# Layer norms of a vision tower: variance over all partitions, reciprocal root by logarithm and exponential on ScalarE

## The chip, the cores and the metric

One Trainium2 chip, one of its cores. The metric is the device time of one launch in microseconds (us), as the median of several runs. Before the change three runs gave 2570.67, 2575.01 and 2576.96 us.

## What is computed

The input is 16 images of 128 patches of 192 numbers. A first stage makes tokens, a class token is put in front of each image (129 tokens, 2064 in all), and then come eight residual blocks of the form `h = h + block(layernorm(h))`. The one piece that the change touches is the norm:

```python
def _layernorm(x, axis=-1, eps=1e-05):
    m = jnp.mean(x, axis=axis, keepdims=True)
    v = jnp.var(x, axis=axis, keepdims=True)
    return (x - m) / jnp.sqrt(v + eps)

h = h + _L0_attn_ref(_layernorm(h, axis=-1), ...)     # linear attention
h = h + _L0_ffn_ref(_layernorm(h, axis=-1), ...)      # grouped experts
h = h + _L1_attn_ref(_layernorm(h, axis=-1), ...)     # Mamba in both directions; a second norm (eps 1e-12) inside
h = h + _L1_ffn_ref(_layernorm(h, axis=-1), ...)      # quantised MLP
h = h + _L2_attn_ref(_layernorm(h, axis=-1), ...)     # group attention
h = h + _L2_ffn_ref(_layernorm(h, axis=-1), ...)      # shared experts
h = h + _L3_attn_ref(_layernorm(h, axis=-1), ...)     # collaborative attention
h = h + _L3_ffn_ref(_layernorm(h, axis=-1), ...)      # gelu experts
```

## The kernel before

`h` and its normed copy `xn` stay in SBUF, channels on the partitions: 96 partitions by 2 halves by 2064 tokens (`HALF` is 96). The stages follow one another. Each stage is a block of five instruction streams, one for each engine, which meet only at semaphores; between two blocks all engines meet. A semaphore wait that is written ahead of an instruction holds everything behind it on its engine.

The function `layer_norm` (line 83) runs six times: before linear attention (`linattn_norm`), before Mamba (`mamba_norm`), on Mamba's output (`mamba_out_norm`), before the quantised MLP (`quant_norm`), before group attention (`groupattn_norm`) and before collaborative attention (`collab_norm`). The norms ahead of the three expert stages are part of the stage `route` and are not touched; `route` takes a root by ScalarE at L886.

One norm goes over six tiles of 344 tokens. For tile t:

- GpSimd adds the two channel halves (`add`, L136); TensorE multiplies by a 96x96 matrix of 1/192, which leaves the mean on all 96 partitions (`mean`, L156); VectorE subtracts it (`centre`, L212, into one of four buffers).
- ScalarE squares (`square`, L195); GpSimd adds the halves of the squares (L145).
- `variance` (L164): four small products, with 86 tokens of the squares as weights and one column of the averaging matrix as data. The variance comes out with tokens on the partitions, 86x4.
- ScalarE takes the root (L203, 86x4), VectorE the reciprocal (L228, 86x4).
- `spread` (L173): four products with the identity bring the reciprocal roots back to 96 partitions x 344 tokens; VectorE multiplies (`scale`, L218).

The order is written out by hand. TensorE's is mean(t+2), variance(t), spread(t-1). ScalarE's is square(t+1), then the root of t. VectorE's is centre(t+2), reciprocal(t), scale(t-1). A function of ScalarE needs its table; a table load is an instruction of its own on ScalarE's stream (`ACT_TABLE_LOAD` in the profile), put in by the compiler where the function's table is not the one that is loaded.

Mamba's stage uses ScalarE for Exp (L2083, L2139, L2143, L2175), Square (L2147), Ln (L2087, L2152) and Silu (L2156, L2160), and the code there waits on plain semaphores in the same way.

Of the kernel before, what the change touches and what calls it, by code (L numbers as in the profile page):

```python
# [16 lines left out]
ACT = mybir.ActivationFunctionType  # L17
# [9 lines left out]
HALF = D // 2  # L27
T = ITEMS * N
TILE = 344
TILES = T // TILE  # L30
assert TILES * TILE == T
RT = 86
# [50 lines left out]
def layer_norm(nc, dram, h, xn, name, prefetch=None, epsilon=1e-5):  # L83

    PER = TILE // RT
    with Stage(nc, name) as st:
        averager = st.sb("averager", [HALF, HALF])
        ident = st.sb("ident", [RT, RT])
        eps = st.sb("eps", [RT, 1])
        added = st.sb("added", [HALF, T])
        centred = st.sb("centred", [HALF, 4, 2, TILE])
        squared = st.sb("squared", [HALF, 2, 2, TILE])  # L100
        squares = st.sb("squares", [HALF, 2, TILE])
        std = st.sb("std", [RT, TILES, PER])
        rstd = st.sb("rstd", [RT, TILES, PER])
        mean_ps = st.ps("mean", [HALF, 2, 512])
        var_ps = st.ps("var", [RT, 2, 512])
        wide_ps = st.ps("wide", [HALF, 2, 512])
        loaded = st.sem("loaded")
        consts = st.sem("consts")
        added_ready = st.sem("added_ready")
        squares_ready = st.sem("squares_ready")  # L110
        mean_ready = st.sem("mean_ready")
        centred_ready = st.sem("centred_ready")
        squared_ready = st.sem("squared_ready")
        var_ready = st.sem("var_ready")
        std_ready = st.sem("std_ready")
        rstd_ready = st.sem("rstd_ready")
        wide_ready = st.sem("wide_ready")
        xn_ready = st.sem("xn_ready")

        def cols(t):  # L120
            return slice(t * TILE, (t + 1) * TILE)

        with st.block() as block:
            @block.sync
            def _(sp):
                sp.dma_start(ident[:], dram["ident"][0:RT, 0:RT]).then_inc(loaded, 16)
                if prefetch:
                    prefetch(sp)

            @block.gpsimd  # L130
            def _(pool):
                pool.memset(averager[:], 1.0 / D).then_inc(consts, 1)
                pool.memset(eps[:], epsilon).then_inc(consts, 1)

                def add(t):
                    pool.tensor_tensor(added[:, cols(t)], h[:, 0, cols(t)], h[:, 1, cols(t)],  # L136
                                       ALU.add).then_inc(added_ready, 1)

                for t in range(3):
                    add(t)  # L140
                for t in range(TILES):
                    pool.wait_ge(squared_ready, t + 1)
                    if t >= 2:
                        pool.wait_ge(var_ready, t - 1)
                    pool.tensor_tensor(squares[:, t % 2, :], squared[:, t % 2, 0, :], squared[:, t % 2, 1, :],  # L145
                                       ALU.add).then_inc(squares_ready, 1)
                    if t + 3 < TILES:
                        add(t + 3)

            @block.tensor  # L150
            def _(pe):
                def mean(t):
                    if t >= 2:
                        pe.wait_ge(centred_ready, t - 1)
                    pe.wait_ge(added_ready, t + 1)
                    pe.matmul(mean_ps[:, t % 2, 0:TILE], averager[:], added[:, cols(t)],  # L156
                              start=True, stop=True).then_inc(mean_ready, 1)

                def variance(t):
                    pe.wait_ge(squares_ready, t + 1)  # L160
                    if t >= 2:
                        pe.wait_ge(std_ready, t - 1)
                    for c in range(PER):
                        mm = pe.matmul(var_ps[:, t % 2, c:c + 1], squares[:, t % 2, c * RT:(c + 1) * RT],  # L164
                                       averager[:, 0:1], start=True, stop=True)
                    mm.then_inc(var_ready, 1)

                def spread(t):
                    pe.wait_ge(rstd_ready, t + 1)
                    if t >= 2:  # L170
                        pe.wait_ge(xn_ready, t - 1)
                    for c in range(PER):
                        mm = pe.matmul(wide_ps[:, t % 2, c * RT:(c + 1) * RT],  # L173
                                       rstd[:, t, c:c + 1].broadcast_to([RT, HALF]), ident[:], start=True, stop=True)
                    mm.then_inc(wide_ready, 1)

                pe.wait_ge(consts, 2)
                mean(0)
                mean(1)
                pe.wait_ge(loaded, 16)  # L180
                for t in range(TILES):
                    if t + 2 < TILES:
                        mean(t + 2)
                    variance(t)
                    if t:
                        spread(t - 1)
                spread(TILES - 1)

            @block.scalar
            def _(act):  # L190
                def square(t):
                    act.wait_ge(centred_ready, t + 1)
                    if t >= 2:
                        act.wait_ge(squares_ready, t - 1)
                    act.activation(squared[:, t % 2], centred[:, t % 4], ACT.Square).then_inc(squared_ready, 1)  # L195

                act.wait_ge(consts, 2)
                square(0)
                for t in range(TILES):
                    if t + 1 < TILES:  # L200
                        square(t + 1)
                    act.wait_ge(var_ready, t + 1)
                    act.activation(std[:, t], var_ps[:, t % 2, 0:PER], ACT.Sqrt, bias=eps[:]).then_inc(std_ready, 1)  # L203

            @block.vector
            def _(dve):
                def centre(t):
                    dve.wait_ge(mean_ready, t + 1)
                    if t >= 4:
                        dve.wait_ge(squared_ready, t - 3)  # L210
                        dve.wait_ge(xn_ready, t - 3)
                    dve.tensor_tensor(centred[:, t % 4], h[:, :, cols(t)],  # L212
                                      mean_ps[:, t % 2, 0:TILE].unsqueeze(1).broadcast_to([HALF, 2, TILE]),
                                      ALU.subtract).then_inc(centred_ready, 1)

                def scale(t):
                    dve.wait_ge(wide_ready, t + 1)
                    dve.tensor_tensor(xn[:, :, cols(t)], centred[:, t % 4],  # L218
                                      wide_ps[:, t % 2, 0:TILE].unsqueeze(1).broadcast_to([HALF, 2, TILE]),
                                      ALU.mult).then_inc(xn_ready, 1)  # L220

                centre(0)
                centre(1)
                for t in range(TILES):
                    if t + 2 < TILES:
                        centre(t + 2)
                    dve.wait_ge(std_ready, t + 1)
                    dve.reciprocal(rstd[:, t], std[:, t]).then_inc(rstd_ready, 1)  # L228
                    if t:
                        scale(t - 1)  # L230
                scale(TILES - 1)


CUT = ((0, 65), (65, 64))
# [251 lines left out]
def linear_attention(nc, dram, h, xn):  # L486
# [9 lines left out]
    with Stage(nc, "linattn") as st:  # L496
# [15 lines left out]
        def loads(sp):  # L512
# [3 lines left out]
            sp.dma_start(mask[:], dram["head_mask"]).then_inc(loaded, 16)  # L516

        layer_norm(nc, dram, h, xn, "linattn_norm", loads)
        k_v_ps = st.ps("k_v_ps", [65, 2, 512])
        kv_bank = st.ps("kv_ps", [HALF, 512])  # L520
# [924 lines left out]
def ungated_blocks(nc, h, name, E, k, HID, act_fn, up, down, weights, x_tok, home, xs, z, ident, scattered, scatter):  # L1445
# [4 lines left out]
    BANKS = 2  # L1450
    PER = U // BANKS
    HIDS = 3
# [2061 lines left out]
```

## Time and profile before

| | before |
|---|---|
| median of three runs | 2575.01 us |
| lowest and highest run | 2570.67 and 2576.96 us |
| span of the profiled execution, first to last instruction | 2570.0 us |
| TensorE clock granted, mean over the span | 0.862 |
| TensorE busy (matmul) | 2131.3 us |
| VectorE busy | 1474.4 us |
| ScalarE busy | 1049.4 us |
| GpSimd busy | 1166.1 us |

The profiled execution has its span as its own time; no other time of it is listed. Busy time is summed over the whole span, over stages with different limits. PE is TensorE, PEld its weight loads, DVE VectorE, ACT ScalarE, POOL GpSimd. A granted clock of 0.50 is the lower of the two levels (1.2 GHz), 1.00 the upper (2.4 GHz).

### The profile page before, as it was taken

How to read it: one execution, taken by the hardware profiler on the slowest of the kernel's cores; microseconds unless marked ns; L12 is line 12 of the kernel's file. 1: busy time of each engine (PE TensorE's matmuls, PEld its weight loads, DVE VectorE, ACT ScalarE, POOL GpSimd, SP SyncE). 2: the span in 40 equal slices, each digit the busy share in tenths (PEclk: the TensorE clock that was granted, in tenths of full speed). 3: DMA queues.
4: the chain of work that ended last, by engine and by line, in shares of the span. 5: the costliest groups of instructions: out<-in, count | busy, mean ns of one | idle time of the engine just before them, and what ended most of it. 6: DMA issues, size and time to landing. Idle time of an engine off the chain costs nothing. (4 is left out here: it accounts for less than half of the span.)

```text
span 2570.0 us, 32435 instructions
## 1 busy us (share of the span) xinstructions
PE 2131.3 (83%) x10456; PEld 1529.1 (60%) x10456; DVE 1474.4 (57%) x2450; ACT 1049.4 (41%) x2353; POOL 1166.1 (45%) x918
## 2 busy tenths in 40 slices
PE   7897619957999999999877689889996999935996
PEld 5565317735556555565535468745674657725995
DVE  6466404444999999999995645451244236651222
ACT  3213103316888888888863433221121113411221
POOL 1200455541898988989974320031143135423221
PEclk9696759956999999999997579879895979957997
DMA  7003123350111111111110000040122000061112
GB/s 275 11 1 83 45 74 104 103 144 34 39 45 51 50 51 42 43 51 50 51 33 26 1 12 2 16 110 12 35 75 66 1 1 1 1 172 61 37 37 82
DMA packets 74280, 136.71 MB, mean 53 GB/s; under 512 B 13817, under 2 KB 61064, under 8 KB 69189
## 3 DMA queue, kind: packets, MB, share of 16 engines
q1 hardware_dynamic: 60038, 109.12, 14.2%
q0 software_dynamic: 14080, 25.53, 2.9%
q8 instruction: 90, 1.47, 0.2%
q14 instruction: 72, 0.59, 0.1%
HBM read 91.36 MB, written 46.28 MB: 54 GB/s over the span
## 5 line engine op out<-in xcount | busy, mean ns | idle before, releaser
L1969 POOL TENSOR_TENSOR mamba_seen<-mamba_state,mamba_c_all 128x774 f32<-128x774 f32 x256 | 440.9, 1740 | 84.9 <-DVE mamba_state L2266 81.3
L2266 DVE TENSOR_TENSOR_SCAN mamba_state<-mamba_decay,mamba_inject_ps 128x774 f32<-128x774 f32 x256 | 450.0, 1758 | 1.9 <-ACT mamba_decay L2175 1.9
L2049 PE MATMUL mamba_y_ps<-mamba_seen,bimamba_ident 128*128 128x387 f32 x1024 | 376.2, 489 | 1.7 <-POOL mamba_seen L1969 1.5
L2175 ACT ACTIVATE mamba_decay<-mamba_dt,mamba_A 128x256 f32<-128x256 f32 x768 | 329.6, 499 | 10.6 <-DVE mamba_state L2266 9.0
L2252 DVE TENSOR_TENSOR mamba_inject_ps<-mamba_dtu,mamba_b_ps 128x774 f32<-128x774 f32 x256 | 248.1, 969 | 22.7 <-PE mamba_b_ps L2035 13.5
L2049 PEld LDWEIGHTS mamba_y_ps<-mamba_seen,bimamba_ident 128*128 128x128 f32 x1024 | 176.5, 192 | 86.6 <-POOL mamba_seen L1969 4.2
L2964 POOL TENSOR_TENSOR collab_keys<-collab_k_all,collab_mixing 108x1548 f32<-108x1548 f32 (+1 forms) x32 | 89.8, 2827 | 142.6 <-POOLq L67 83.9
L2035 PE MATMUL mamba_b_ps<-mamba_parts,bimamba_sel 128*128 128x258 bf16 x256 | 72.0, 281 | 61.7 <-DVE mamba_inject_ps L2252 58.2
L1509 POOL DMA_INDIRECT geluexp_z<-geluexp_mlp_sent_rows,geluexp_mlp_rows x40 | 53.0, 1326 | 151.7 <-DVE geluexp_mlp_sent_rows L1606 147.3
L1534 PE MATMUL geluexp_mlp_hid_ps<-geluexp_mlp_xt,geluexp_mlp_held 96*128 96x128 f32 x960 | 116.3, 279 | 0.0
L1534 PEld LDWEIGHTS geluexp_mlp_hid_ps<-geluexp_mlp_xt,geluexp_mlp_held 96*128 96x128 f32 x960 | 115.0, 196 | 0.0
L1280 POOL DMA_INDIRECT grouped_z<-grouped_mlp_sent_rows,grouped_mlp_rows x80 | 78.0, 975 | 77.8 <-DVE grouped_mlp_sent_rows L1406 56.7
L1280 POOL DMA_INDIRECT shared_z<-shared_mlp_sent_rows,shared_mlp_rows x40 | 39.0, 975 | 153.1 <-DVE shared_mlp_sent_rows L1406 151.0
L1392 DVE TENSOR_TENSOR grouped_mlp_hid<-grouped_mlp_hid_ps,grouped_mlp_s 128x128 f32<-128x128 f32 x80 | 23.3, 292 | 141.2 <-ACT grouped_mlp_s L1376 134.7
L1057 POOL DMA_INDIRECT grouped_xs<-grouped_x_tok,grouped_pos x68 | 65.9, 969 | 81.5 <-SPq L67 61.1
L2035 PEld LDWEIGHTS mamba_b_ps<-mamba_parts,bimamba_sel 128*128 128x128 bf16 x256 | 24.7, 97 | 127.7 <-DVE mamba_inject_ps L2252 114.8
L1313 PE MATMUL grouped_mlp_hid_ps<-grouped_up,grouped_mlp_xt 96*128 (+1 forms) x320 | 90.3, 405 | 7.6 <-DVE grouped_mlp_hid L1392 4.9
L3221 PE MATMUL collab_s_ps<-collab_keys,collab_q_all 108*128 108x387 f32 (+1 forms) x256 | 95.4, 496 | 0.8 <-PEq L67 0.8
L1582 ACT ACTIVATE geluexp_mlp_hid<-geluexp_mlp_hid_ps 128x768 f32<-128x768 f32 x40 | 32.4, 811 | 149.1 <-PE geluexp_mlp_hid_ps L1534 149.1
L1606 DVE TENSOR_SCALAR geluexp_mlp_sent_rows<-geluexp_mlp_y_ps,geluexp_mlp_rows 128x192 f32<-128x192 f32 x40 | 16.7, 417 | 126.1 <-PE geluexp_mlp_y_ps L1544 126.1
L1544 PE MATMUL geluexp_mlp_y_ps<-geluexp_down,geluexp_mlp_hid 128*128 x480 | 84.4, 326 | 0.0
L1194 DVE SCALAR_TENSOR_TENSOR shared_dense_hid<-shared_dense_gate_ps,shared_dense_s 128x512 f32<-128x512 f32 (+1 forms) x30 | 17.6, 588 | 110.6 <-PE shared_dense_gate_ps L1139 108.0
(698 smaller groups left out, 4836.1 us busy)
## 6 DMA issues: line engine op xcount, KB each, us to landing
mamba_c_all<-mamba_c SPq DMA_DIRECT2D x32, 1032.0 KB, 5.5
grouped_xs<-embed_empty SPq DMA_DIRECT2D x1, 7760.0 KB, 27.5
grouped_mlp_rows<-grouped_xs SPq DMA_DIRECT2D x20, 388.0 KB, 3.3
grouped_x_tok<-grouped_z SPq DMA_DIRECT2D x16, 384.0 KB, 6.3
geluexp_up<-in_geluexp_up SPq DMA_DIRECT2D x1, 4608.0 KB, 26.7
geluexp_down<-in_geluexp_down SPq DMA_DIRECT2D x1, 4608.0 KB, 37.2
shared_xs<-embed_empty SPq DMA_DIRECT2D x1, 3880.0 KB, 34.7
geluexp_xs<-embed_empty SPq DMA_DIRECT2D x1, 3880.0 KB, 41.2
```

What stands on the lines that cost most here:

```text
L1280: pool.indirect_dma_start(out=z, out_offset=bass.IndirectOffsetOnAxis(ap=rows[:, q % 3, b % FETCH, D:D + 1].bitcast(mybir.dt.uint32), axis=0),
L1313: mm = pe.matmul(hid_ps[:, b % 2, a, 0:part], xt[0:r, b % 2, j, :], up[0:r, j, ds(e * W + a * part, part)], start=(j == 0), stop=(j == 1))
L1534: mm = pe.matmul(hid_ps[:, b % 2, u // PER, (u % PER) * BLK:(u % PER + 1) * BLK], held[:, b % 2, j, u * 128:(u + 1) * 128], xt[:, b % 2, j ...
L1544: mm = pe.matmul(y_ps[:, b % 2, 0:D], hid[:, b % HIDS, u, :], down[:, ds(e * (U * D) + u * D, D)], start=(u == 0), stop=(u == U - 1))
L1969: pool.tensor_tensor(seen[:, s % SEEN_BUFS].rearrange("p (c n) -> p c n", c=IC), state[:, s % STATE_BUFS].rearrange("p (c n) -> p c n", c=IC),
L2035: pe.matmul(b_ps[:, 0:MT], sel[:, n, :], parts[:, t % PARTS_BUFS, :], start=True, stop=True).then_inc(sem["b_done"], 1)
L2049: mm = pe.matmul(y_ps[:, i, 0:PART], ident[:], seen[:, s % SEEN_BUFS, i * PART:(i + 1) * PART], start=False, stop=(n == STATES - 1))
L2175: ins = act.activation(decay[:, buf, c, :, a:b], by_item(dt[:, t % 2])[:, c, :, a:b], ACT.Exp, scale=A[:, back(t), c, n:n + 1])
L2252: dve.tensor_tensor(by_item(inject_ps[:, s % 2, 0:FLAT]), by_item(dtu[:, t % 2]), b_ps[:, 0:MT].rearrange("p (b n) -> p b n", b=MG).unsque ...
L2266: dve.tensor_tensor_scan(flat[0], flat[1], flat[2], 0.0, ALU.mult, ALU.add).then_inc(sem["scanned"], 1)
L2964: pool.tensor_tensor(keys[0:R[j], b % 2, j], k_all[0:R[j], j, item(b)].unsqueeze(1).broadcast_to([R[j], H, N]), mixing[0:R[j], j, :].unsqu ...
L3221: mm = pe.matmul(s_ps[:, i, 0:PER * N], q_all[0:R[j], j, patches(b)], keys[0:R[j], b % 2, j, i * PER:(i + 1) * PER, :].rearrange("p h n -> ...
```

## The change

In `layer_norm` the variance is computed as the mean is: one product of the whole averaging matrix with the 344 columns of the squares, which leaves the variance on all 96 partitions. ScalarE reads it from PSUM with Ln (bias eps), writes 96x344 to SBUF, waits for that write, and computes Exp with scale -0.5, again 96x344. VectorE multiplies by that. The reciprocal, the spreading products, the identity matrix and its load (the first DMA of SyncE's queue in each norm) go, with two semaphores. `scale(t)` stands where `reciprocal(t)` and `scale(t-1)` stood.

```diff
     def variance(t):
         pe.wait_ge(squares_ready, t + 1)
         if t >= 2:
-            pe.wait_ge(std_ready, t - 1)
-        for c in range(PER):
-            mm = pe.matmul(var_ps[:, t % 2, c:c + 1], squares[:, t % 2, c * RT:(c + 1) * RT],
-                           averager[:, 0:1], start=True, stop=True)
-        mm.then_inc(var_ready, 1)
-
-    def spread(t):
-        pe.wait_ge(rstd_ready, t + 1)
-        if t >= 2:
-            pe.wait_ge(xn_ready, t - 1)
-        for c in range(PER):
-            mm = pe.matmul(wide_ps[:, t % 2, c * RT:(c + 1) * RT],
-                           rstd[:, t, c:c + 1].broadcast_to([RT, HALF]), ident[:], start=True, stop=True)
-        mm.then_inc(wide_ready, 1)
+            pe.wait_ge(log_ready, t - 1)
+        pe.matmul(var_ps[:, t % 2, 0:TILE], averager[:], squares[:, t % 2, :],
+                  start=True, stop=True).then_inc(var_ready, 1)
...
     for t in range(TILES):
         if t + 1 < TILES:
             square(t + 1)
         act.wait_ge(var_ready, t + 1)
-        act.activation(std[:, t], var_ps[:, t % 2, 0:PER], ACT.Sqrt, bias=eps[:]).then_inc(std_ready, 1)
+        act.activation(log_var[:, t % 2], var_ps[:, t % 2, 0:TILE], ACT.Ln, bias=eps[:]).then_inc(log_ready, 1)
+        act.wait_ge(log_ready, t + 1)
+        if t >= 2:
+            act.wait_ge(xn_ready, t - 1)
+        act.activation(rstd[:, t % 2], log_var[:, t % 2], ACT.Exp, scale=-0.5).then_inc(rstd_ready, 1)
...
     def scale(t):
-        dve.wait_ge(wide_ready, t + 1)
+        dve.wait_ge(rstd_ready, t + 1)
         dve.tensor_tensor(xn[:, :, cols(t)], centred[:, t % 4],
-                          wide_ps[:, t % 2, 0:TILE].unsqueeze(1).broadcast_to([HALF, 2, TILE]),
+                          rstd[:, t % 2].unsqueeze(1).broadcast_to([HALF, 2, TILE]),
                           ALU.mult).then_inc(xn_ready, 1)
...
     for t in range(TILES):
         if t + 2 < TILES:
             centre(t + 2)
-        dve.wait_ge(std_ready, t + 1)
-        dve.reciprocal(rstd[:, t], std[:, t]).then_inc(rstd_ready, 1)
-        if t:
-            scale(t - 1)
-    scale(TILES - 1)
+        scale(t)
```

## Rows read from the trace of the kernel before

**Rows 1.** Busy time by engine in `linattn_norm` and `mamba_out_norm`: time, busy and count, PEclk, DMA.
```profile
84.00:104.20 20.20, 18.91 (x103) 16.48 (x102) 9.73 (x17) 5.00 (x11) 7.82 (x9) 0.50 0.00 1
...
1372.00:1391.40 19.40, 17.29 (x104) 14.82 (x102) 10.04 (x17) 6.65 (x13) 7.96 (x9) 0.61 0.00 1
```

**Rows 2.** Timeline of ScalarE in `linattn_norm`: start, length, what [idle before, releaser].
```profile
84.05 0.78 ACT L195 ACTIVATE linattn_norm_squared<-linattn_norm_centred 96x688 f32<-96x688 f32 x1 [0.30 <-DVE linattn_norm_centred L212]
86.16 0.26 ACT L203 ACTIVATE linattn_norm_std<-linattn_norm_var,linattn_norm_eps 86x4 f32<-86x4 f32 x1 [1.33 <-PE linattn_norm_var L164]
86.32 0.76 ACT L195 ACTIVATE linattn_norm_squared<-linattn_norm_centred 96x688 f32<-96x688 f32 x1
88.49 0.26 ACT L203 ACTIVATE linattn_norm_std<-linattn_norm_var,linattn_norm_eps 86x4 f32<-86x4 f32 x1 [1.41 <-PE linattn_norm_var L164]
...
92.10 0.26 ACT L203 ACTIVATE linattn_norm_std<-linattn_norm_var,linattn_norm_eps 86x4 f32<-86x4 f32 x1 [2.69 <-PE linattn_norm_var L164]
```

**Rows 3.** Timeline of VectorE: end of `linattn_norm` (two rows), end of `mamba_out_norm`.
```profile
86.45 0.17 DVE L228 RECIPROCAL linattn_norm_rstd<-linattn_norm_std 86x4 f32<-86x4 f32 x1 [1.14 <-ACT linattn_norm_std L203]
...
103.33 0.87 DVE L218 TENSOR_TENSOR xn<-linattn_norm_centred,linattn_norm_wide 96x688 f32<-96x688 f32 x1 [0.41 <-PE linattn_norm_wide L173]
...
1390.54 0.87 DVE L218 TENSOR_TENSOR xn<-mamba_out_norm_centred,mamba_out_norm_wide 96x688 f32<-96x688 f32 x1 [0.41 <-PE mamba_out_norm_wide L173]
```

**Rows 4.** Groups of `linattn_norm` by line: busy us, mean ns, idle before.
```profile
L173 PE MATMUL linattn_norm_wide<-linattn_norm_ident,linattn_norm_rstd 86*96 86x86 f32 x48 | 9.1, 375 | 0.0
...
L164 PE MATMUL linattn_norm_var<-linattn_norm_averager,linattn_norm_squares 96*86 96x1 f32 x48 | 7.5, 278 | 0.4 <-POOL linattn_norm_squares L145 0.4
L145 POOL TENSOR_TENSOR linattn_norm_squares<-linattn_norm_squared 96x344 f32<-96x344 f32 x6 | 5.5, 909 | 7.5 <-ACT linattn_norm_squared L195 7.5
L218 DVE TENSOR_TENSOR xn<-linattn_norm_centred,linattn_norm_wide 96x688 f32<-96x688 f32 x6 | 5.2, 868 | 5.2 <-PE linattn_norm_wide L173 5.2
L156 PE MATMUL linattn_norm_mean<-linattn_norm_added,linattn_norm_averager 96*96 96x344 f32 x7 | 5.0, 798 | 0.0
```

**Rows 5.** Timeline of ScalarE in Mamba's stage: Exp, Square, Ln, and the table loads.
```profile
608.55 0.93 ACT L2143 ACTIVATE mamba_high<-mamba_high,mamba_consts 128x774 f32<-128x774 f32 x1
609.38 0.93 ACT L2147 ACTIVATE mamba_poly<-mamba_low,mamba_consts 128x774 f32<-128x774 f32 x1
610.32 1.28 ACT L2152 ACT_TABLE_LOAD   x1
611.62 0.94 ACT L2152 ACTIVATE mamba_high<-mamba_high,mamba_consts 128x774 f32<-128x774 f32 x1
...
652.54 1.28 ACT L2152 ACT_TABLE_LOAD   x1
653.83 0.94 ACT L2152 ACTIVATE mamba_high<-mamba_high,mamba_consts 128x774 f32<-128x774 f32 x1
654.79 1.28 ACT L2175 ACT_TABLE_LOAD   x1
656.09 1.31 ACT L2175 ACTIVATE mamba_decay<-mamba_dt,mamba_A 128x256 f32<-128x256 f32 x3
```

**Rows 6.** Groups of ScalarE by line: table loads, and the shapes nearest to 96x344.
```profile
L2175 ACT ACT_TABLE_LOAD x32 | 41.1, 1283 | 0.6
...
L2160 ACT ACTIVATE mamba_sz<-mamba_sz 128x774 f32<-128x774 f32 x16 | 13.3, 834 | 0.0
...
L2505 ACT ACTIVATE quant_y<-quant_y_ps,quant_out_cols,quant_scale 96x344 f32<-96x344 f32 x12 | 7.0, 629 | 11.5 <-PE quant_y_ps L2464 11.5
```

**Rows 7.** Timeline at the start of `mamba_out_norm`: ScalarE's table load, TensorE's first variance.
```profile
1371.64 1.51 ACT L195 ACTIVATE mamba_out_norm_squared<-mamba_out_norm_centred 96x688 f32<-96x688 f32 x2 [3.34 <-DVE mamba_out_norm_centred L212]
1373.17 1.28 ACT L203 ACT_TABLE_LOAD   x1
1374.46 0.26 ACT L203 ACTIVATE mamba_out_norm_std<-mamba_out_norm_var,mamba_out_norm_eps 86x4 f32<-86x4 f32 x1
...
1373.46 0.77 PE L164 MATMUL mamba_out_norm_var<-mamba_out_norm_averager,mamba_out_norm_squares 96*86 96x1 f32 x8 [1.03 <-POOL mamba_out_norm_squares L145]
```

**Rows 8.** Loads by line in the stages after: the first function of `route`, of Mamba, of group attention.
```profile
L886 ACT ACT_TABLE_LOAD x2 | 2.6, 1283 | 18.6 <-DVE shared_route_mv L960 9.4 <-DVE geluexp_route_mv L960 9.2
L2083 ACT ACT_TABLE_LOAD x1 | 1.3, 1283 | 3.7 <-PEq L67 3.7
L2754 ACT ACT_TABLE_LOAD x1 | 1.3, 1283 | 3.7 <-PEq L67 3.7
```

**Rows 9.** Busy time by engine in the first microseconds of the stages after three norms.
```profile
104.80:109.50 4.70, 4.67 (x8) 1.86 (x9) 0.00 (x0) 0.00 (x0) 0.00 (x0) 0.50 0.01 3
109.50:114.00 4.50, 3.95 (x22) 2.47 (x21) 1.50 (x4) 0.49 (x1) 0.00 (x0) 0.96 0.00 0
585.50:590.00 4.50, 4.48 (x11) 3.57 (x12) 4.48 (x20) 4.06 (x8) 1.08 (x8) 0.50 0.00 0
590.00:594.50 4.50, 4.50 (x20) 3.83 (x19) 2.45 (x14) 0.86 (x2) 0.00 (x0) 0.88 0.02 4
```

More of the change, by code:

```diff
@@ L83, in layer_norm @@
 def layer_norm(nc, dram, h, xn, name, prefetch=None, epsilon=1e-5):
-    PER = TILE // RT
     with Stage(nc, name) as st:
         averager = st.sb("averager", [HALF, HALF])
-        ident = st.sb("ident", [RT, RT])
-        eps = st.sb("eps", [RT, 1])
+        eps = st.sb("eps", [HALF, 1])
         added = st.sb("added", [HALF, T])
@@ L101, in layer_norm @@
         squares = st.sb("squares", [HALF, 2, TILE])
-        std = st.sb("std", [RT, TILES, PER])
-        rstd = st.sb("rstd", [RT, TILES, PER])
+        log_var = st.sb("log_var", [HALF, 2, TILE])
+        rstd = st.sb("rstd", [HALF, 2, TILE])
         mean_ps = st.ps("mean", [HALF, 2, 512])
-        var_ps = st.ps("var", [RT, 2, 512])
-        wide_ps = st.ps("wide", [HALF, 2, 512])
-        loaded = st.sem("loaded")
+        var_ps = st.ps("var", [HALF, 2, 512])
         consts = st.sem("consts")
@@ L114, in layer_norm @@
         var_ready = st.sem("var_ready")
-        std_ready = st.sem("std_ready")
+        log_ready = st.sem("log_ready")
         rstd_ready = st.sem("rstd_ready")
-        wide_ready = st.sem("wide_ready")
         xn_ready = st.sem("xn_ready")
@@ L125, in _ @@
             def _(sp):
-                sp.dma_start(ident[:], dram["ident"][0:RT, 0:RT]).then_inc(loaded, 16)
                 if prefetch:
@@ L179, in _ @@
                 mean(1)
-                pe.wait_ge(loaded, 16)
                 for t in range(TILES):
@@ L184, in _ @@
                     variance(t)
-                    if t:
-                        spread(t - 1)
-                spread(TILES - 1)
             @block.scalar
@@ L226, in _ @@
                         centre(t + 2)
-                    dve.wait_ge(std_ready, t + 1)
-                    dve.reciprocal(rstd[:, t], std[:, t]).then_inc(rstd_ready, 1)
-                    if t:
-                        scale(t - 1)
-                scale(TILES - 1)
+                    scale(t)
 CUT = ((0, 65), (65, 64))
```

## The prediction

> **What bounds the kernel now.** The page's first two parts give TensorE 83% of the span, but that is a mean over a dozen stages; the change lives in six short ones, so the busy time by stretch comes first [rows 1]. The reader is to see that in a norm TensorE is busy 18.91 of 20.20 us at a granted clock of 0.50, while ScalarE is busy 5.00. The groups by line [rows 4] say with what: the spreading products take 9.1 us and the variance products 7.5 us of a norm, the mean products (344 columns each) less than either. The timeline of ScalarE [rows 2] shows the effect: it waits 1.4 to 2.7 us for each variance. The beat of a tile is the distance between roots, 92.10 - 88.49 = 3.61 us in the middle of the norm, and less where no mean is left to compute. From the first root (86.16) to the end of the last scale (103.33 + 0.87 = 104.20, [rows 3]) a norm takes 18.04 us. `mamba_out_norm` starts with TensorE at the upper clock (0.61 on average, [rows 1]) and takes 1390.54 + 0.87 - 1374.46 = 16.95 us [rows 3, 7]. The four other norms repeat the pattern of `linattn_norm`.
>
> So the change takes away the two groups that bound the norm, and what counts is what takes their place. That is ScalarE.
>
> **What is removed.** The 48 + 48 small matmul passes (9.1 + 7.5 us) are replaced by 12 passes of 344 columns, which have the price of the mean's, 0.80 us in the mean [rows 4]; TensorE then has 24 such passes, at the beat some 3 us for a tile at the lower clock (2 x 0.69 for two products that follow one another would be less; I keep the larger). The reciprocal (0.17 us) goes too. The identity's DMA goes; the work before the first root waits for GpSimd, TensorE, VectorE and ScalarE in turn and not for it, so I count it at nothing, and at 0.3 us a norm if I misread that.
>
> **What is added on ScalarE.** First the instructions. Ln reads 96x344 from PSUM with a bias from SBUF. The nearest row is L2505, the same shape from PSUM with a bias and a scale from SBUF, 629 ns [rows 6]. The slope from Square 96x688 (763 ns, the 0.76 of [rows 2]) and Silu 128x774 (834 ns) is 71/86 = 0.83 ns a column; the root 86x4 with the same bias takes 260 ns, so Ln takes 260 + 340 x 0.83 = 0.54 us. I take 0.54 and keep 0.63 as the upper end. Exp has no operand from SBUF but its input: 763 - 344 x 0.83 = 0.48 us.
>
> Then the tables. The change puts Ln and Exp in turns on one stream. Mamba's stage does that already, and its timeline settles what it costs [rows 5]. After Exp (608.55) comes Square without a load, then a load of 1.28 us before Ln. Going back, Ln runs from 653.83 to 654.77, a load of 1.28 follows at 654.79, and the next Exp starts at 656.09. Nothing but the two functions stands between. So each direction has its load, and Square runs with Exp's table. From the end of one function to the start of the other is 653.83 - 652.52 = 1.31 us, and 1.32 the other way: the load starts when the instruction before has ended and hides nothing. The mean of 32 such loads is 1283 ns, with 0.6 us of idle time before all 32 together [rows 6].
>
> The Trainium skill (ScalarE: Activation LUTs, section "Table sets: the hidden batching unit") says that a set called natural_log_exp_and_others holds both functions, so that a logarithm followed by an exponential needs one load. By it the whole change would come out as the first rival below, near 2540 us; the rows at 652.54 and 654.79 go against it, since a placement with that set would have needed no load at 654.79. The same page (section "What ACT_TABLE_LOAD costs") puts a switch at 1.28 us and a drain of about 1.38 us; the timeline has 1.31 from end to start, and the sum by the page would be some 90 us higher than mine.
>
> **The new beat.** In the middle of a norm ScalarE does Exp(t), square(t+2), load, Ln(t+1), load, Exp(t+1). Square may start 0.10 us before the instruction ahead of it ends (86.32 against 86.16 + 0.26, [rows 2]). So: Exp 0.48 - 0.10, square 0.76, load 1.31, Ln 0.54, load 1.31: 4.30 us. The wait of Exp for its own Ln lies before the load at worst, some 0.05 us more. Do the others keep up? GpSimd has two additions of 0.91 us in a beat, VectorE two operations of 0.87 us, TensorE at most 3 us [rows 4]. variance(t) needs the square of t, which ScalarE finished a load, a Ln, a load and an Exp earlier (3.6 us); the squares' addition and the product take 0.91 + 0.8 = 1.7 us of it. centre(t+2) stands ahead of scale(t) on VectorE, and square(t+3) comes a beat later. So ScalarE never waits and is the bound.
>
> **The whole norm.** square(1) ends at 84.83. The load for Ln goes ahead of the wait for the variance: in `mamba_out_norm` it starts at 1373.17, while the variance starts only at 1373.46 [rows 7]. It is over at 84.83 + 1.31 = 86.14, so Ln(0) starts where the root did, 86.16. Then Exp(0) starts 0.54 + 1.31 = 1.85 us later; four beats of 4.30 bring Exp(4); the last has no square, 0.48 + 1.31 + 0.54 + 1.31 = 3.64. The last Exp ends after 0.48, VectorE follows after 0.03 (as the reciprocal does after the root, 86.45 against 86.42, [rows 2, 3]) and scale takes 0.87. Sum: 1.85 + 17.20 + 3.64 + 0.48 + 0.03 + 0.87 = 24.07 us against 18.04: 6.0 us more a norm. In `mamba_out_norm` the same 24.07 stand against 16.95: 7.1 us. Six norms: 5 x 6.03 + 7.12 = 37.3 us. The extra 0.05 of the own wait in 24 or so beats adds 1.2, and I take half, 0.6.
>
> **Beside the norms.** A norm now leaves Exp's table. Mamba's first load and group attention's first load go [rows 8]; both stand at the start of a stage where ScalarE then waits for TensorE, which is busy 4.48 of the first 4.50 us at the lower clock in Mamba's [rows 9]: nothing gained, at most 1.3 us each. `grouped_route` follows linear attention, whose own ScalarE work needs no table, and took Sqrt's table over from the norm. It now needs a load, as the two other routes do (L886 x2, with the idle time before it, so exposed, [rows 8]). The root of the first chunk is then 1.28 us late, but VectorE has its next measurements between. I count 0.1 us and keep 1.3. TensorE's clock: it stays at 0.50 through the norm although TensorE is busy, and for 4.5 us of the next stage, and is up in the stretch after [rows 1, 9]. So the busy norm earns the next stage nothing and the emptier one should lose nothing: zero, with the third rival for the other case.
>
> Sum on the span: 2570.0 + 37.3 + 0.6 + 0.1 = 2608.0 us. The span lies 5.0 below the median shown and 0.7 below the lowest run; I add the difference of 38.0 to the median: 2613.0 us.
>
> **The rivals.**
>
> *One load for both functions (7%).* The order of functions in the norm lets the compiler choose a common table. For it: nothing in the trace excludes that such a table exists. Against it: L2175's load straight behind Ln. Then ScalarE's beat is 0.38 + 0.76 + 0.54 - 0.10 + 0.48 and one own wait, about 1.7 us, GpSimd's two additions take 1.82, and with hand-offs I put the beat at 2.0. The norm then takes 0.6 + 5 x 2.0 + 0.48 + 0.03 + 0.87 = 12.0 us, 6.0 less than before (4.9 in `mamba_out_norm`), in all 35 us: 2540 us. This is the case on the other side, and it decides at the table: ScalarE's beat with one load in each tile (1.7 + 1.3 = 3.0) would still be faster than 3.61, with two it is not.
>
> *A switch that costs more than its load (3%).* If the pipe had to be emptied for longer than the 0.02 us that the rows show, 66 exposed loads (72 less the first of each norm) would each add to it; with one whole load length more, 66 x 1.28 = 84 us, the time would be 2697 us. Against it: [rows 5].
>
> *The clock comes up later after the norm (7%).* TensorE has little to do in the last 4 us of the new norm. If the stages behind linear attention's, Mamba's, group attention's and collaborative attention's norms spent another 4.5 us at half clock, with TensorE busy nearly throughout, each would lose about 2.3 us: 9 us, 2622 us. For it: the clock falls during `mamba_out_norm`. Against it: in [rows 9] it rises at the same distance from the stage's start whatever came before.
>
> **How the numbers follow.** Forecast 83%, rivals 7, 3 and 7%. The forecast's own spread: 0.09 us more for each Ln gives 36 x 0.09 = 3 us, waits up to 0.1 us a tile 3.6, the route's load 1.3, later clock part of 9; downwards, an overlap of 0.1 at each load would give 6.6 and the removed loads 2.6; the medians of three runs can differ by 3. The range 2604 to 2623 holds it and the third rival and leaves out the other two. No change is told from a change at 0.3%, 7.7 us: faster 0.07, the same 0.01, slower 0.92.
>
> **What would show it.** In the profile after: twelve table loads a norm, 72 of L-lines of the norm in all, each 1.28 us, two a tile; ScalarE busy in a norm's middle without a gap, Exp to Exp 4.30 us; VectorE's scale waiting for ScalarE; TensorE busy about a third; first Ln at the same distance from the norm's start as the root was. It is wrong if Exp follows Ln without a load, if Square has a third load, if ScalarE waits for the variance, or if the stages behind the norms change their length.

## The result: 1.4% slower, and the profile after

| | before | after |
|---|---|---|
| median of four runs | 2574.36 us | 2609.39 us |
| lowest and highest run | 2570.67 and 2576.96 us | 2607.13 and 2609.85 us |
| span of the profiled execution | 2570.0 us | 2607.7 us (its own time 2609.45) |
| TensorE busy | 2131.3 us | 2092.6 us |
| ScalarE busy | 1049.4 us | 1161.8 us |
| GpSimd busy | 1166.1 us | 1166.0 us |

The ratio of the times is 1.0142, with an interval of 1.0125 to 1.0159. It is slower by more than a measurement can miss. 2613 us was forecast. TensorE was relieved of 38.7 us, and the kernel became 35 us slower: ScalarE got 112.4 us more, and in the norms it took TensorE's place as the bound. One execution of the last experiment's kernel took 4218 us, which no trace explains, and is left out of that kernel's median and ratio below.

The table loads of the changed kernel, by line (count, busy us, mean ns, idle before). L182 is Ln, L186 is Exp, L865 the root in `route`:

```profile
L182 ACT ACT_TABLE_LOAD x36 | 46.2, 1283 | 0.6
L186 ACT ACT_TABLE_LOAD x36 | 46.2, 1283 | 0.7
...
L865 ACT ACT_TABLE_LOAD x3 | 3.8, 1283 | 29.7 <-DVE grouped_route_mv L939 11.4 <-DVE shared_route_mv L939 9.7 <-DVE geluexp_route_mv L939 8.6
```

36 + 36 is twelve a norm, two a tile: every Ln and every Exp has its own, 92.4 us in all. A few other loads went, so the kernel has 152 loads where it had 86: 84.7 of ScalarE's 112.4 us are loads, and the rest is the wider functions.

ScalarE in `linattn_norm` of the changed kernel, in order of time, to be held against [rows 2]:

```profile
83.03 0.78 ACT L174 ACTIVATE linattn_norm_squared<-linattn_norm_centred 96x688 f32<-96x688 f32 x1 [0.30 <-DVE linattn_norm_centred L195]
83.83 1.28 ACT L182 ACT_TABLE_LOAD   x1
85.27 0.54 ACT L182 ACTIVATE linattn_norm_log_var<-linattn_norm_var,linattn_norm_eps 96x344 f32<-96x344 f32 x1 [0.15 <-PE linattn_norm_var L157]
85.83 1.28 ACT L186 ACT_TABLE_LOAD   x1
87.12 0.49 ACT L186 ACTIVATE linattn_norm_rstd<-linattn_norm_log_var 96x344 f32<-96x344 f32 x1
87.52 0.76 ACT L174 ACTIVATE linattn_norm_squared<-linattn_norm_centred 96x688 f32<-96x688 f32 x1
88.30 1.28 ACT L182 ACT_TABLE_LOAD   x1
89.59 0.54 ACT L182 ACTIVATE linattn_norm_log_var<-linattn_norm_var,linattn_norm_eps 96x344 f32<-96x344 f32 x1
90.15 1.28 ACT L186 ACT_TABLE_LOAD   x1
91.45 0.49 ACT L186 ACTIVATE linattn_norm_rstd<-linattn_norm_log_var 96x344 f32<-96x344 f32 x1
```

The brackets are what to look at. In [rows 2] every root has one, 1.33 to 2.69 us of waiting for TensorE. Here, behind the square at the top, only the first Ln has one, 0.15 us; after it nothing is idle, and each line starts where the one ahead of it ends. The beat is 91.45 - 87.12 = 4.33 us, and 2.56 us of it are loads.

VectorE and TensorE in the same norm, grouped by line:

```profile
L157 PE MATMUL linattn_norm_var<-linattn_norm_squares,linattn_norm_averager 96*96 96x344 f32 x12 | 8.0, 768 | 9.5 <-POOL linattn_norm_squares L139 9.5
...
L201 DVE TENSOR_TENSOR xn<-linattn_norm_centred,linattn_norm_rstd 96x688 f32<-96x688 f32 x6 | 5.2, 871 | 17.6 <-ACT linattn_norm_rstd L186 17.6
```

Against [rows 4]: scale takes the same time (5.2 us for six), but VectorE now waits 17.6 us for ScalarE ahead of it, where it waited 5.2 us for TensorE. The arrow has moved from PE to ACT.

Length of each norm, from the start of its first centre to the end of its last scale, by the timelines of both traces: 22.2 us before and 28.5 after in each of five norms, 20.7 and 28.0 in `mamba_out_norm`. That is 5 x 6.3 + 7.3 = 38.8 us, where the spans differ by 37.7. All that lies outside the norms together came out some 1 us shorter. That is a sum of larger parts: the stretch from the first norm to the second took 455.4 us for 458.8, and the one from `groupattn_norm` to `collab_norm` 448.4 for 444.6. In the traces of the experiments, where these stages keep nearly the same work, the first of them took 454.7 to 457.6 us and the second 443.7 to 448.9.

### The profile page after: what moved, and what is told of

Its sections match the earlier page's. It is cut to its first block and busy times, and to the rows that moved or that the text cites. A ratio compares the mean times of both kernels' runs of the same rounds, so it can differ in the third digit from the quotient of the medians.

```text
span 2607.7 us, 31475 instructions
## 1 busy us (share of the span) xinstructions
PE 2092.6 (80%) x9952; PEld 1457.0 (56%) x9952; DVE 1466.3 (56%) x2414; ACT 1161.8 (45%) x2455; POOL 1166.0 (45%) x918
## 5 line engine op out<-in xcount | busy, mean ns | idle before, releaser
L1987 PE MATMUL mamba_work_ps<-mamba_upad,mamba_diag 128*128 128x258 f32 x336 | 80.0, 380 | 0.0
```

## The experiments

The times of the kernel before differ between the sessions (medians 2574, 2567, 2570 us), so ratios to the before of the same session are what is compared.

### All loads written out, ahead of the waits

The theory was that 72 loads on ScalarE's own stream are the price. A rival was their place: that they cost because the compiler put them behind waits. A small class around ScalarE's stream writes the loads itself, with the same tables for the same functions. It keeps the waits back, and `flush` writes them behind the load:

```diff
+    def wait_ge(self, sem, value):
+        self.waits.append((sem, value))
+
+    def activation(self, out, in_, func, **kw):
+        sets = SETS_OF.get(str(func).split(".")[-1])
...
+        if sets and loaded_set[0] not in sets:
+            loaded_set[0] = JOINT if self.joint and JOINT in sets else sets[0]
+            self.act.preload_act_table_set(loaded_set[0])
+        self.flush()
+        return self.act.activation(out, in_, func, **kw)
```

> The changed kernel with every table load of ScalarE written out: the same tables for the same functions, each load ahead of the semaphore waits of its function. The norms keep their 12 loads. Theory (the loads are the price, and in a norm ScalarE never waits, so nothing can hide them): the norm from its first centre to its last scale stays at 28.5 us and the beat at 4.32 us; only the loads that start after a wait outside the norms (six: three routes, two in the shared dense part, one in the quantised MLP) may hide, at most 1.3 us each: 2602 to 2609 us. Rival (the loads cost because they stand behind waits): the norms fall by several us each, to 2580 us or less.

Measured: 2601.28 us, ratio 1.0135 (1.0113 to 1.0158), against 1.0142 for the changed kernel. The norms take 28.5 us as there. Place is not the cause. In the quantised MLP the first Gelu's load did hide: the stretch from the end of `quant_norm` to the next norm took 72.3 us, where it took 74.2 in the changed kernel.

### One table set for both functions, in the norms

With the loads written out, Ln and Exp can both name the set that holds both. Mamba's and the other stages keep the tables they had:

```diff
+        if sets:
+            sets = (JOINT,) if self.joint and JOINT in sets else sets[:1]
...
-            yield Streams(block, False)
+            yield Streams(block, self.name.endswith("_norm"))
```

> As the run with loads ahead, but in the norms Ln and Exp both use the table set that holds both, so a norm has one load in place of 12; the stages behind keep their tables. Theory (72 loads of 1.31 us on ScalarE's stream made the change slow): ScalarE's beat would be 1.7 us and TensorE's two 344-column products become the bound, 4 passes of about 0.6 us at the lower clock, 2.4 to 2.7 us a tile; the norm falls from 28.5 to about 18.5 us, six norms 60 us: 2540 to 2555 us, which is below the kernel before. Rival (the cost is the width: Ln and Exp over 96x344 and the wait between them): the beat stays near 4 us, 2595 us or more.

Measured: 2530.99 us, ratio 0.9864 (0.9840 to 0.9888): 36 us faster than the kernel before, with the same functions over the same shapes as the changed kernel. The norms take 15.9 to 17.3 us, by the traces 33 us less in all than in the kernel before; the rest of the gain lies outside them. ScalarE in `linattn_norm` of this kernel, in order of time (L65 is the one line from which all functions are issued):

```profile
83.57 1.28 ACT L63 ACT_TABLE_LOAD   x1
85.01 0.54 ACT L65 ACTIVATE linattn_norm_log_var<-linattn_norm_var,linattn_norm_eps 96x344 f32<-96x344 f32 x1 [0.15 <-PE linattn_norm_var L209]
85.58 0.49 ACT L65 ACTIVATE linattn_norm_rstd<-linattn_norm_log_var 96x344 f32<-96x344 f32 x1
85.98 0.76 ACT L65 ACTIVATE linattn_norm_squared<-linattn_norm_centred 96x688 f32<-96x688 f32 x1
87.30 0.54 ACT L65 ACTIVATE linattn_norm_log_var<-linattn_norm_var,linattn_norm_eps 96x344 f32<-96x344 f32 x1 [0.56 <-PE linattn_norm_var L209]
87.88 0.49 ACT L65 ACTIVATE linattn_norm_rstd<-linattn_norm_log_var 96x344 f32<-96x344 f32 x1
```

The reader is to see Exp 0.57 us behind the start of Ln, so the wait of Exp for its own Ln costs 0.03 us, and the wait for TensorE back (0.56). The change's idea is sound; its tables undid it. The norm came out shorter than expected (15.9 in `linattn_norm` against 18.5 us), for the greater part because TensorE's clock did not stay at the lower level, of which more below.

### One load a tile

> The one-set norms with a load put back ahead of every Ln (the set that is loaded already is loaded again): 6 loads a norm, no other edit. Theory (a load takes 1.31 us of ScalarE's stream whatever it loads, and ScalarE then is the bound): the beat is 0.40 + 0.76 + 1.31 + 0.54 + 0.03 = 3.0 us, the norm from first centre to last scale 4.3 + 5 x 3.0 + 1.9 = 21.2 us against 16.0 with one load and 22.3 in the kernel before; five norms gain 1.1 us on the kernel before, mamba_out_norm loses some 0.5, the loads ahead of waits elsewhere gain about 5: 10 us under the kernel before. Rival (it is the change of table that costs, or a load hides where ScalarE has slack): within 5 us of the one-set norms.

```diff
-        if sets and loaded_set[0] not in sets:
+        again = self.joint and str(func).endswith("Ln")
+        if sets and (loaded_set[0] not in sets or again):
```

Measured: 2559.16 us, ratio 0.9958 (0.9943 to 0.9973), 10 us under the kernel before. The norm takes 20.8 us (20.3 in `mamba_out_norm`). ScalarE in `linattn_norm`:

```profile
84.74 0.76 ACT L66 ACTIVATE linattn_norm_squared<-linattn_norm_centred 96x688 f32<-96x688 f32 x1
85.52 1.28 ACT L64 ACT_TABLE_LOAD   x1
86.81 0.54 ACT L66 ACTIVATE linattn_norm_log_var<-linattn_norm_var,linattn_norm_eps 96x344 f32<-96x344 f32 x1
87.39 0.49 ACT L66 ACTIVATE linattn_norm_rstd<-linattn_norm_log_var 96x344 f32<-96x344 f32 x1
87.78 0.76 ACT L66 ACTIVATE linattn_norm_squared<-linattn_norm_centred 96x688 f32<-96x688 f32 x1
```

The beat is 3.04 us (84.74 to 87.78 between squares). Loading the set that is in place costs the full 1.28 us. With one load a tile the new layout beats the old one; with two (4.32) it doesn't. The loads do not all cost the same: the first five that were put back made the norm 4.9 us longer (15.9 to 20.8), since ScalarE had waited for other engines before, and six more, with ScalarE the bound, 7.7 us (20.8 to 28.5), which is 1.28 us each.

### Two loads a tile in the old layout

The kernel before, with the narrow root and the reciprocal replaced by narrow Ln and Exp, and all else as it was:

```diff
-    act.activation(std[:, t], var_ps[:, t % 2, 0:PER], ACT.Sqrt, bias=eps[:]).then_inc(std_ready, 1)
+    act.activation(std[:, t], var_ps[:, t % 2, 0:PER], ACT.Ln, bias=eps[:]).then_inc(std_ready, 1)
+    act.wait_ge(std_ready, t + 1)
+    act.activation(rstd[:, t], std[:, t], ACT.Exp, scale=-0.5).then_inc(rstd_ready, 1)
...
-    dve.wait_ge(std_ready, t + 1)
-    dve.reciprocal(rstd[:, t], std[:, t]).then_inc(rstd_ready, 1)
```

> The kernel before (variance on 86x4, spreading products kept) with its root and reciprocal replaced by Ln and Exp on 86x4, tables placed by the compiler, so 12 loads a norm. Theory (the loads): ScalarE's beat is square 0.76, two loads of 1.31, Ln 0.26, Exp 0.19, less an overlap of 0.1 = 3.73 us, in every beat, where before the beats were 3.61 in the middle and 2.4 at both ends: about 4 us more a norm, 2595 to 2603 us. Rival (the wide shapes are the price of the change): with the narrow shapes kept this is no slower than the kernel before, 2575 us or, with the reciprocal gone, less.

Measured: 2599.54 us, ratio 1.0128 (1.0109 to 1.0148). The norm takes 26.6 us, 4.4 more than before, at a beat of 3.76 us:

```profile
87.01 0.20 ACT L205 ACTIVATE linattn_norm_rstd<-linattn_norm_std 86x4 f32<-86x4 f32 x1
87.12 0.76 ACT L195 ACTIVATE linattn_norm_squared<-linattn_norm_centred 96x688 f32<-96x688 f32 x1
87.90 1.28 ACT L203 ACT_TABLE_LOAD   x1
89.20 0.26 ACT L203 ACTIVATE linattn_norm_std<-linattn_norm_var,linattn_norm_eps 86x4 f32<-86x4 f32 x1
89.47 1.28 ACT L205 ACT_TABLE_LOAD   x1
90.77 0.20 ACT L205 ACTIVATE linattn_norm_rstd<-linattn_norm_std 86x4 f32<-86x4 f32 x1
```

Alone, without one wide function, the alternation makes most of the loss: by the traces the six norms are 27 us longer than before, where the changed kernel's are 38.8 us longer. The wider functions add the rest, 4.32 - 3.76 = 0.56 us a beat. The two ratios, 1.0128 and 1.0142, would make the share of the loads look larger, but their intervals overlap.

### Half the loads, by order

ScalarE's order in pairs of tiles, tables by the compiler:

```diff
+                square(1)
+                for u in range(0, TILES, 2):
+                    for t in (u, u + 1):
+                        act.wait_ge(var_ready, t + 1)
+                        act.activation(log_var[:, t % 2], var_ps[:, t % 2, 0:TILE], ACT.Ln, bias=eps[:]).then_inc(log_ready, 1)
+                    if u + 2 < TILES:
+                        square(u + 2)
+                    for t in (u, u + 1):
+                        act.wait_ge(log_ready, t + 1)
+                        if t >= 2:
+                            act.wait_ge(xn_ready, t - 1)
+                        act.activation(rstd[:, t % 2], log_var[:, t % 2], ACT.Exp, scale=-0.5).then_inc(rstd_ready, 1)
+                    if u + 3 < TILES:
+                        square(u + 3)
```

> The changed kernel with ScalarE's order in pairs of tiles: Ln(t), Ln(t+1), square, Exp(t), Exp(t+1), square; 6 loads a norm in place of 12, tables placed by the compiler, all else the same. Theory (each load on the stream costs its 1.31 us): 36 loads fewer are 47 us; a wait for the second variance of each pair gives back some 0.7 us a pair, 8 to 10 us in all: 2565 to 2580 us. Rival (width or the wait between Ln and Exp): within 5 us of the changed kernel, 2604 us or more.

Measured: 2596.75 us, ratio 1.0129 (1.0100 to 1.0159). This missed: 36 loads fewer gave about 1.8 us a norm (26.7 against 28.5) in place of 6. ScalarE in `linattn_norm` says why:

```profile
89.80 0.87 ACT L189 ACTIVATE linattn_norm_rstd<-linattn_norm_log_var 96x344 f32<-96x344 f32 x2
92.01 0.78 ACT L174 ACTIVATE linattn_norm_squared<-linattn_norm_centred 96x688 f32<-96x688 f32 x1 [1.34 <-DVE linattn_norm_centred L200]
92.81 1.28 ACT L182 ACT_TABLE_LOAD   x1
94.10 0.54 ACT L182 ACTIVATE linattn_norm_log_var<-linattn_norm_var,linattn_norm_eps 96x344 f32<-96x344 f32 x1
95.33 0.54 ACT L182 ACTIVATE linattn_norm_log_var<-linattn_norm_var,linattn_norm_eps 96x344 f32<-96x344 f32 x1 [0.68 <-PE linattn_norm_var L157]
...
97.84 0.87 ACT L189 ACTIVATE linattn_norm_rstd<-linattn_norm_log_var 96x344 f32<-96x344 f32 x2
```

A pair takes 97.84 - 89.80 = 8.04 us where two beats took 8.65: two loads less (2.56), and some 2.0 us of new waits. The 0.68 was in the expectation. The 1.34 was not: square(u + 3) waits for centre(u + 3), which stands behind scale on VectorE, and scale waits for the Exp that now comes late. The single order had that work done under the loads. Fewer loads by grouping are worth what they save less the overlap that grouping breaks.

### One function in place of two, and the reciprocal on VectorE

```diff
-    act.activation(log_var[:, t % 2], var_ps[:, t % 2, 0:TILE], ACT.Ln, bias=eps[:]).then_inc(log_ready, 1)
...
-    act.activation(rstd[:, t % 2], log_var[:, t % 2], ACT.Exp, scale=-0.5).then_inc(rstd_ready, 1)
+    act.activation(rstd[:, t % 2], var_ps[:, t % 2, 0:TILE], ACT.Abs_reciprocal_sqrt,
+                   bias=eps[:]).then_inc(rstd_ready, 1)
```

> The changed kernel with one function, Abs_reciprocal_sqrt, 96x344 from PSUM, in place of Ln and Exp, tables placed by the compiler: one load a norm, and one wide function less on ScalarE. Theory: with the loads gone ScalarE is not the only bound; the chain square, GpSimd's addition, the variance product, the function, scale sets the beat, so taking Exp away as well gives less than its 0.49 us a tile: the norm takes 14.5 to 16 us, against 16.0 with both functions in one set. Outside the norms the loads after waits stay, some 5 us more than there: 2528 to 2540 us on a chip where the kernel before takes 2567. Rival (ScalarE's two wide functions still set the beat at one set): 0.49 us a tile goes in full, 3 us a norm, 13 us.

Measured: 2533.01 us, ratio 0.9864 (0.9838 to 0.9889), norms of 14.9 to 16.2 us. The theory holds: on top of one table, one function less gives about 1 us a norm, and not the 3 us of the rival. The other variant keeps Sqrt on ScalarE, over 96x344, and puts `dve.reciprocal(rstd[:, t % 2], log_var[:, t % 2])` ahead of scale:

> The changed kernel with Sqrt on ScalarE, 96x344 from PSUM, and the reciprocal on VectorE, 96x344, in place of Ln and Exp: one load a norm, tables placed by the compiler. Theory: ScalarE is free, and VectorE becomes the bound: the reciprocal 96x258 took 1.76 us, so 96x344 takes 2.3; the beat is 2.3 + 2 x 0.87 less overlaps = 3.9 to 4.0 us, nearly that of the two loads: the norm 27 to 28 us, five to six more than in the kernel before, about 30 us slower than it. Rival (with the loads gone the wide layout is faster by itself, whatever follows): about 30 us faster than the kernel before.

Measured: 2595.86 us, ratio 1.0103 (1.0078 to 1.0128), norms of 26.0 us (25.7 in `mamba_out_norm`), a little under the expected 27. VectorE in `linattn_norm`:

```profile
90.58 2.29 DVE L209 RECIPROCAL linattn_norm_rstd<-linattn_norm_log_var 96x344 f32<-96x344 f32 x1
92.90 0.87 DVE L199 TENSOR_TENSOR xn<-linattn_norm_centred,linattn_norm_rstd 96x688 f32<-96x688 f32 x1
93.69 0.86 DVE L193 TENSOR_TENSOR linattn_norm_centred<-h,linattn_norm_mean 96x688 f32<-96x688 f32 x1
94.47 2.29 DVE L209 RECIPROCAL linattn_norm_rstd<-linattn_norm_log_var 96x344 f32<-96x344 f32 x1
```

No idle time again, on another engine: 3.89 us a beat, of which the wide reciprocal is 2.29, where the narrow one of [rows 3] took 0.17. With the tables out of the way, the wide layout alone still loses if its reciprocal is the bound. What the kernel before bought with its spreading products is a reciprocal over four columns.

### One set in every stage, and all of it together

> As the one-set norms, and the set with both functions is used for Exp and Ln in every stage: in Mamba's stage about 32 of 64 loads go (Silu's stay), 41 us of ScalarE's time. Theory (a load costs only where ScalarE is the bound; in Mamba's stage VectorE's scan is, which waits 1.9 us for ScalarE in all): the stage shortens only at its start, 0 to 6 us under the one-set norms. Rival (each load gone gives its 1.31 us): 40 us under them.

Measured: 2529.27 us, ratio 0.9845 (0.9821 to 0.9868), which the intervals don't part from 0.9864 with one set in the norms alone. All loads of the two kernels, one set in the norms (L63) and one set everywhere (L61), each in a fence:

```profile
L63 ACT ACT_TABLE_LOAD x88 | 112.9, 1283 | 18.7 <-PEq L119 16.5 <-PEq L3532 0.8
```

```profile
L61 ACT ACT_TABLE_LOAD x52 | 66.7, 1283 | 15.6 <-PEq L117 13.9 <-PEq L3530 0.8
```

36 loads, 46 us of ScalarE's time, are gone, and the stretch between `mamba_norm` and `mamba_out_norm` went from 784.8 to 783.0 us. The other traces with these loads in Mamba's stage have 785.0 to 786.2 us there. The bound in that stage is VectorE's scan (L2266 before), and it waits 1.9 us for ScalarE with the loads and 2.5 us without them. The same instruction costs its full length in a norm and nearly nothing in Mamba's stage.

> The norms with one function (Abs_reciprocal_sqrt), and in every stage the loads written out ahead of their waits, with the one set for Exp and Ln elsewhere. Theory (the gains found so far stand in different places and add): the norms as with one function, 15.0 to 16.2 us each, about 1 us a norm under the one-set norms; Mamba's stage 1 to 2 us and the routes 3 to 5 us under those of the one-function kernel: a ratio to the kernel before of 0.982 to 0.985. Rival (what remains differs by no more than the runs do): 0.9845, as with one set in all stages.

Measured: 2527.84 us, ratio 0.9830 (0.9802 to 0.9858). The point lies in the expected range, but its interval covers the rival's 0.9845 too, so whether the gains add is not settled by the times. By the trace the norms take 15.0 us in four of six and up to 15.9, and the stretch in Mamba is 782.6 us. It, the one-function kernel and the two one-set kernels are faster than both the kernel before and the changed one.

## Why the prediction was right, and which of its steps missed

- *The loads.* Forecast: Ln and Exp load in turns, 72 loads in the norms, each 1.31 us from end to start, and Square with Exp's table. Measured: 72, each 1283 ns, with 0.02 us between, no third load for Square. Reading the alternation off Mamba's stage [rows 5] settled the sign; with one set named by hand the same functions were 36 us faster than before. The Trainium skill (ScalarE: Activation LUTs, section "Table sets: the hidden batching unit") says that one set holds both functions, so that a logarithm and then an exponential need one load. The run that names this set by hand agrees, with one load a norm; with the tables placed by the compiler the trace does not, with 72. The rival worked out for it, 2540 us, was met at a ratio of 0.9864, some 2539 us on the chip of the first runs. The Trainium skill (the same page, section "What ACT_TABLE_LOAD costs") puts a switch at a load of 1.28 us and a drain of about 1.38 us. The load is met (1283 ns); the 0.02 us between the lines above leave no room for the drain in this kernel.
- *The beat.* 4.30 forecast, 4.32 to 4.33 measured. Ln took 543 ns (0.54), Exp 490 (0.48), Square 0.76.
- *The whole norm.* 24.07 us from the first Ln to the end, 24.20 measured (85.27 to 108.60 + 0.87). Missed: "Ln(0) starts where the root did". It waits 0.15 us for the variance, since the first variance product of 344 columns takes 1.46 us from start to end, and the four small ones took 1.33. That is 0.13 us at the start, and the beats add another 0.13. So a norm lost 6.3 us and not 6.0, 7.3 and not 7.1 in `mamba_out_norm`: 38.8 us for 37.3. That ScalarE would wait for the variance was one of the prediction's own signs of being wrong; it does so once a norm, and the bound is the one forecast all the same.
- *Exp's own wait.* 0.6 us in all were counted; 0.03 us a tile by the run with one set, none where a load follows Ln anyway. That term should have been nothing.
- *TensorE.* "Busy about a third" was too little: it was busy 13.14 of 28.48 us in `linattn_norm` and 14.28 of 28.49 in `mamba_norm`. And the mean products are not "less than either" in the norm before: the line of [rows 4] holds seven of their twelve passes, and all twelve take 8.1 us, where the variance products take 7.5. Neither figure stands in the sum.
- *Beside the norms.* Mamba's first load went and gave nothing: TensorE's first products start 1.85 and 1.86 us apart in the two traces (585.52 and 587.37, 593.75 and 595.61). `grouped_route` got its load, exposed, and the first scaled chunk came 2.75 us after the first statistics in place of 2.69: 0.06 us, for 0.1 forecast. Collaborative attention's first load (L3114 before) went as well, which the prediction did not name; it had no idle time ahead of it.
- *The clock.* Busy time by stretch in the changed kernel, the starts of linear attention's and Mamba's stages, as [rows 9]:

```profile
110.08:114.78 4.70, 4.67 (x8) 1.83 (x9) 0.00 (x0) 0.00 (x0) 0.00 (x0) 0.50 0.00 0
114.78:119.28 4.50, 4.07 (x22) 2.62 (x21) 1.50 (x4) 0.49 (x1) 0.00 (x0) 0.91 0.00 0
593.70:598.20 4.50, 4.45 (x11) 3.55 (x12) 4.44 (x20) 2.93 (x7) 1.10 (x8) 0.50 0.00 0
598.20:602.70 4.50, 4.50 (x17) 3.75 (x16) 2.48 (x14) 0.86 (x2) 0.00 (x0) 0.77 0.01 4
```

The second stretches have 0.91 and 0.77 where they had 0.96 and 0.88. So the rise comes later by 4.5 x 0.05 / 0.5 = 0.5 us and by 4.5 x 0.11 / 0.5 = 1.0 us, and not by the 4.5 us of the third rival. Behind `groupattn_norm` it comes later still. Group attention's stage, the same distances behind the norm's end, first in the kernel before and then in the changed one:

```profile
1525.10:1529.60 4.50, 4.50 (x38) 4.12 (x37) 1.89 (x7) 1.36 (x8) 0.00 (x0) 0.86 0.00 0
1529.60:1534.10 4.50, 4.50 (x43) 4.30 (x43) 2.49 (x9) 2.11 (x11) 0.00 (x0) 1.00 0.01 4
```

```profile
1553.90:1558.40 4.50, 4.50 (x24) 4.07 (x23) 1.17 (x4) 0.56 (x4) 0.00 (x0) 0.50 0.00 0
1558.40:1562.90 4.50, 4.50 (x21) 4.16 (x20) 1.42 (x6) 1.42 (x6) 0.00 (x0) 0.51 0.00 0
```

TensorE is busy throughout in both, at 0.50 and 0.51 for 0.86 and 1.00. That is (0.36 + 0.49) x 4.5 = 3.8 us of full clock, the whole difference of that stretch (448.4 for 444.6 us). So "zero" failed in this stage of this execution, by the mechanism of the third rival. The change alone does not explain it: the run with the loads ahead has the changed kernel's norms, 0.96 and 1.00 in the same place, and 443.7 us for the stretch. The run with the one function, the one with the wide reciprocal and the last one, with other norms, have 448.0 to 448.9 us. What decides it stays open.

- *The sum.* 38.0 us on the span were forecast and 37.7 measured; on the medians 35.0, with 32 to 41 by the interval. The norms are right to 1 us (37.3 + 0.6 forecast, 38.8 measured), and that is the prediction's merit. That the total is right to 0.3 us is luck: 3.8 us of late clock, counted at zero, stand against 4.8 us by which other stages, with nearly the same work, came out shorter in this pair of traces. The one-load rival and the longer switch (2697 us) are out by the trace as well as by their times. The late clock (2622 us, four stages) is out as the cause of the loss, but one of its four stages showed it.

## What to carry to other kernels

Two functions of ScalarE that take turns in a loop pay a table load each way unless both run from one loaded set. See in the profile what the compiler did (`ACT_TABLE_LOAD`, counted by line) before putting them there, and name the common set by hand where there is one. Price such a load by the stage: on the engine that bounds a stage it is its full 1.28 us (six more made 28.5 us of 20.8), and in a stage bound elsewhere 36 of them were worth some 2 us. When work is taken off a bound engine, add up the beat of every other engine first: here the new beat (4.32 us on ScalarE, or 3.89 on VectorE) lay above the old 3.61.

## What the runs showed of the hardware that was not expected

TensorE's clock was at the lower level through the old norm, although TensorE was busy 18.91 of 20.20 us [rows 1]. In the norm with one set it is busy less and got the upper level in the norm's second half. Busy time by stretch of that kernel, the two parts of `linattn_norm` and the start of the next stage:

```profile
80.70:88.00 7.30, 6.91 (x12) 2.71 (x12) 4.25 (x5) 5.21 (x8) 4.84 (x7) 0.50 0.12 28
88.00:96.70 8.70, 4.01 (x11) 1.18 (x10) 5.91 (x7) 6.50 (x12) 3.47 (x4) 0.89 0.00 1
96.70:102.00 5.30, 4.72 (x8) 1.87 (x9) 0.00 (x0) 0.00 (x0) 0.14 (x2) 0.53 0.00 0
```

What differs in what TensorE does is that the 86-column and one-column products are gone and 344-column ones stand there, with pauses between them. The gain did not reach the next stage, whose first 5.3 us are at 0.53. A pass of 344 columns behind another took 781 ns at the lower level and 453 at the upper. The first beat, at the lower level, is 2.29 us (85.01 to 87.30); all five together took 9.67 us (85.01 to 94.68), where five of 2.29 are 11.45. So by estimate the clock gave 1.8 of the 2.6 us by which this norm came out under the expected 18.5.

Neither difference, the shapes or the pauses, was tried by itself. Two other runs are to be set beside this one. With two loads a tile in the old layout TensorE had pauses between the old products, busy 22.12 of 26.58 us, and the clock was 0.50 over the whole of five of the six norms. In the changed kernel, with 344-column products and longer pauses, it was 0.56 over `linattn_norm` and 0.50 over `mamba_norm`. The cause stays open.
